# Second layers of all experts cast once, DRAM to DRAM, ahead of a routed mixture of experts

### What is the reference?

```python
x = x + attn(layernorm(x))          # 8 sequences x 2048 tokens x 1024, float32
# mixture of experts: E = 16, TOP_K = 2, DFF = 512, two shared experts (fused width 1024)
logits = xf @ gate_w.T
_, topk_idx = jax.lax.top_k(logits + expert_bias, 2)
topk_w = take(sigmoid(logits), topk_idx); topk_w /= topk_w.sum(-1) + 1e-10
for e in range(16):
    h = silu(xf @ w1[e].T + b1[e]) * (xf @ w3[e].T + b3[e])
    y = y + gatew[:, e:e + 1] * (h @ w2[e].T + b2[e])      # w2[e]: 1024 x 512
hs = silu(xf @ sw1.T + sb1) * (xf @ sw3.T + sb3)
y = y + hs @ sw2.T + sb2
return x + y
```

### Which lines change?

Ahead of the shared casts GpSimd issues 32 plain DMAs, two for each expert, that read w2 as float32 and write it as bf16 into a new DRAM tensor. The routed gathers of w2 read that tensor, so they no longer cast; they wait once for all 32. The gathers of w13 are as before.

```diff
+    w2_bf = nc.dram_tensor("w2_bf", [NE * 128, 4096], BF16, kind="Internal").ap()
...
+        def cast_ahead(x):
+            for q in range(2):
+                e.dma_start(out=w2_bf[x * 128:(x + 1) * 128, q * 2048:(q + 1) * 2048],
+                            in_=W["w2"][x * 128:(x + 1) * 128, q * 2048:(q + 1) * 2048]
+                            ).then_inc(landed("ahead"), 16)
+
         def cast_shared(half):
...
+        for x in range(NE):
+            cast_ahead(x)
         e.wait_ge(*pe.of("pv", 11))
         cast_shared(0)
...
         def gather_output(s):
             b, lane = block_of(s), s % LANES
-            e.indirect_dma_start(out=W2[lane], out_offset=None, in_=W["w2"],
+            e.indirect_dma_start(out=W2[lane], out_offset=None, in_=w2_bf,
...
         e.wait_ge(*dve.of("widx"))
+        e.wait_ge(landed("ahead"), 32 * NE)
         e.wait_ge(*pe.of("sh3", 0, 3, 3))
         gather_hidden(0)
         gather_output(0)
```

### What does the profiler show before the change?

How to read it: one execution, slowest core, us unless ns; L and a number is a source line. 1 busy time by engine, 2 the same in 40 slices (tenths; PEclk the granted TensorE clock), 3 DMA queues, 4 the chain that set the end, 5 groups by cost and what they waited for, 6 DMA issues and landing times.

```text
span 951.6 us, 16577 instructions; the slowest of 8 cores (920.9 to 951.6 us)
## 1 busy us (share of the span) xinstructions
PE 733.9 (77%) x6036; PEld 441.8 (46%) x6036; DVE 392.2 (41%) x762; ACT 247.6 (26%) x507; POOL 185.5 (19%) x190
## 2 busy tenths in 40 slices
PE   0567999998999999978755753877597695668894
PEld 0332333344454444457634643755486574653331
DVE  3856543458454762222221311322233132232788
ACT  1567323454524211222211211221132131120000
POOL 0000000000000002132321411433244242113452
PEclk9879999999999999997877967988799798788998
DMA  8860000002166002996999899689938979797997
GB/s 260 219 111 1 1 14 1 1 12 56 40 129 121 2 3 45 176 170 154 189 198 194 152 221 177 145 200 193 195 105 193 213 142 193 176 224 184 281 372 322
DMA packets 37694, 137.68 MB, mean 145 GB/s; under 512 B 13756, under 2 KB 13884, under 8 KB 32624
## 3 DMA queue, kind: packets, MB, share of 16 engines
q0 software_dynamic: 22720, 89.22, 50.0%
q1 hardware_dynamic: 10224, 32.73, 9.4%
q10 hardware_dynamic: 4672, 14.68, 4.5%
HBM read 356.02 MB, written 37.22 MB: 413 GB/s over the span
## 4 chain that ended last, share of the span: by engine, by line
PE 52%; DMA 31%; DVE 8%; issue 5%; ACT 2%; POOL 0%; SPq 0%; DVEq 0%; ACTq 0%; POOLq 0%
DMA warena<-w,hbuf 19%; PE psA L511 8%; PE psB L511 7%; DMA fmA<-w,hbuf 5%; PE psG L511 4%; DMA stage<-L_ffn_sb 3%; PE psH L511 3%; PE psD L511 3%; PE psE L530 2%; PE psC L523 2%; DMA fmA<-y_dr,hbuf 2%; PE psD L524 2%; PE psF L659 2%; PE psH L524 2%; PE psF L523 2%
## 5 line engine op out<-in xcount | busy, mean ns | idle before, releaser
L511 PE MATMUL psA<-hbuf,warena 128*128 128x128 bf16 x512 | 40.1, 251 | 61.0 <-DMA warena<-w,hbuf 59.4
L511 PE MATMUL psB<-hbuf,warena 128*128 128x128 bf16 x992 | 66.1, 228 | 23.4 <-DMA warena<-w,hbuf 22.8
L511 PE MATMUL psG<-hbuf,fmA 128*128 128x128 bf16 x512 | 40.8, 252 | 44.6 <-DMA fmA<-w,hbuf 43.2
L511 PEld LDWEIGHTS psB<-hbuf,warena 128*128 128x128 bf16 x992 | 62.0, 103 | 28.1 <-issue 25.3
L511 PEld LDWEIGHTS psA<-hbuf,warena 128*128 128x128 bf16 x512 | 38.2, 115 | 66.3 <-issue 64.4
L511 PEld LDWEIGHTS psG<-hbuf,fmA 128*128 128x128 bf16 x512 | 38.4, 116 | 49.9 <-issue 47.8
L1419 DVE SCALAR_TENSOR_TENSOR hbuf<-psB,hbuf 128x128 bf16<-128x128 f32 x32 | 9.8, 346 | 119.1 <-PE psB L511 107.8
L402 POOL DMA_INDIRECT stage<-ln_dr,hbuf x24 | 24.1, 1005 | 164.7 <-PE psE L530 104.6
L1419 DVE SCALAR_TENSOR_TENSOR hbuf<-psA,hbuf 128x128 bf16<-128x128 f32 x32 | 9.7, 346 | 107.0 <-PE psA L511 98.2
L530 PE MATMUL psE<-idbf,stage 128*128 128x128 bf16 x304 | 28.2, 244 | 32.0 <-DVE stage L1089 31.3
L389 POOL DMA_DIRECT2D warena<-sw x2 | 1.1, 531 | 253.9 <-PE psE L530 253.9
(11 more groups left out here) (382 smaller groups left out, 1720.7 us busy)
## 6 DMA issues: line engine op xcount, KB each, us to landing
y_dr<-hbuf SPq DMA_DIRECT2D x16, 512.0 KB
y_dr<-pPT SPq DMA_DIRECT2D x16, 512.0 KB
out<-xres ACTq DMA_DIRECT2D x16, 512.0 KB
y_dr<-scr SPq DMA_DIRECT2D x15, 512.0 KB
warena<-sw POOLq DMA_DIRECT2D x3, 2048.0 KB, 18.3
xres<-x_in ACTq DMA_DIRECT2D x4, 1024.0 KB, 15.9
xres<-x_in SPq DMA_DIRECT2D x4, 1024.0 KB, 24.6
warena<-wv POOLq DMA_DIRECT2D x1, 2048.0 KB, 17.3
```

What stands on the lines that cost most here:

```text
L511: m = e.matmul(ps, l, r, start=first and i == 0, stop=final and i == n - 1)
```

### How fast was the old version?

| | before |
|---|---|
| median of 3 runs (lowest to highest) | 955.67 us (954.13 to 1019.58) |
| the profiled execution's own time | 953.44 us |
| its span, slowest core (all cores) | 951.6 us (920.9 to 951.6) |
| PE busy | 733.9 us, 77% |
| DVE, ACT, POOL busy | 392.2, 247.6, 185.5 us |
| DMA | 137.68 MB, mean 145 GB/s |
| chain that ended last | PE 52%, DMA 31%, DVE 8% |
| granted clock, slowest core | 0.902 |

### What did the forecast say?

The prediction took DMA transfers to set the routed stage's pace (engines 0.97 busy), with TensorE waiting for w13 gathers. Seventeen w2 loads shortened from 5.5 to 3.3 us, the copy costing nothing: 955.7 - 38 = 918 us, range 893 to 942.

### Faster or slower?

Faster: a run takes 2.7% less time than it did.

| | before | after |
|---|---|---|
| median of 4 runs each | 954.9 us | 929.35 us |
| ratio, with 95% interval | | 0.973 (0.967 to 0.980) |
| the profiled execution's own time | 953.44 us | 925.0 us |
| its span, slowest core | 951.6 us | 923.2 us |
| mean span of the 8 cores | 937.5 us | 911.1 us |

The kernel is faster by 25.6 us.

A forecast was written before the change was run, and what follows sets the result against it.

The forecast's parts named there:

- TensorE's 103 us of waits can take all of it: Routed stage: TensorE's waits for w13 gathers, 59.4 and 43.2 us in two buffers, can absorb the whole 38 us saving.
- from 5.5 to 3.3 us: Routed stage: queue time of one 1.05 MB w2 gather before and after; 17 of them give back 38 us.
- The 190 GB/s: Write rate read from a routed stretch full of casting gathers, used to price w2 gathers and the copy (88 us).
- all float32 to float32: Last stretch, taken as free of casts: 283 GB/s at a DMA share of 0.88, so about 320 at full.
- fewer waits hold the clock a little better: Routed stage: a small extra gain from TensorE's clock, given no size in the forecast.
- ends near 155 us: Before the shared casts: the 16.8 MB copy takes 88 us from about 66 us, ending long before 262 us.
- a copy that lasts until 330 us: Slower case: shared casts queue behind the copy, shared weights some 65 us late, about 985 us; slower by over 2%: 0.06.
- the time in which GpSimd issues the 32 copies: Ahead of the shared casts: about 17 us of issues while GpSimd has nothing else to do, so off the path.

### Why was the prediction right, with two terms off that cancelled in part?

**The main cause.** The routed stage is paced by expert gathers in one queue, and the w2 gathers now read half the bytes. That took 56.6 us off the DMA engines' busy time in the stage (mean of the cores, 428.1 to 371.5), of which 28.4 us came off the stage (480.8 to 452.4). The kernel went from 954.9 to 929.35 us. That the reads do it is shown by a kernel without any copy, whose w2 gathers fetched half as many float32 columns: equal reads, half the writes, the cast kept, and 927.84 us, with 372.0 us of DMA busy time in the stage. That the copy itself neither helps nor hurts the time is shown by the kernel with the copy but float32 gathers: 956.29 us, beside 957.28 us for the kernel before.

**The time.** Forecast were 918 us and a saving of 38 us; measured 929.35 us and 25.6 us, inside the range of 893 to 942. Direction and place were right. The size was too large by half (38 for 25.6), and its two terms were off in opposite directions. That they cancelled in part was luck. With the relief right (56.6 us) and all of it counted the forecast would have been 899 us; with 38 us of relief and half of it counted, 937 us. The range was wide enough for either.

**Step that failed: "TensorE's 103 us of waits can take all of it".** (The 103 us were two of three rows; the third, of 22.8 us, was left out, which changes nothing here.) The forecast counted every microsecond of relieved queue as a microsecond of time, because the DMA engines were busy nearly all the stage and TensorE's waits were longer than the relief. Only half counted: 56.6 us of relief gave 28.4 us of stage. A lane can't load its next expert until TensorE has finished with the lane's w13 buffer, so when the queue gets faster it also gets empty: the DMA engines' idle time in the stage rose from 52.8 to 80.9 us. TensorE waits for w13 (111.0 us before, 97.0 after), hardly for w2 itself (3.8 us before), and a shorter w2 load shortens the wait for w13 only if it stands ahead of a w13 load. When about the same relief was taken from the w13 gathers (three quarters of their columns fetched, no copy), 49.7 us of queue gave 45.3 us of stage and 908.1 us in all. When every w2 gather but the first of each lane was left out, 99.3 us gave 49.4 us and 903.6 us in all: half once more. So 0.50 is the worth of w2 traffic in this order of issue, and not an accident of one run. That the position in the queue is the reason was not tried by moving a gather; it rests on this comparison, on single waits (a lone w13 load took 18.77 us after and 19.87 us before; 15.98 us when w13 was cut), and on the cores: the four with most w2 loads just ahead of w13 loads became shorter by 32 us, the three with fewest by 21 us, while with w13 cut it was 44 and 50 us.

**Term that was mis-sized: a w2 gather goes "from 5.5 to 3.3 us".** Leaving w2 out shows at most 7.2 us for the float32 load, and the change took 3.4 us off each of some 16.6 loads, so at most 3.8 us are left; the forecast took off 2.2. The 190 GB/s that it took for a casting gather came from a stretch that also held y stores and token gathers, which don't cast. Without any cast under way the kernel before wrote 307 GB/s at a DMA share of 0.88, from 870 us to 952 us of its span; a w2 load of 1.05 MB in 7.2 us is 146 GB/s. The stretch from 850 us that the forecast took for a gather without cast, "all float32 to float32", still held the cast of the shared second layer, which landed near 867 us; that changes its 3.3 us to about 3.0. This error made the forecast too small, the step above too large: 17 x 2.2 = 38 was forecast, 16.6 x 3.4 x 0.50 = 28 happened in the stage.

**Put at nothing:** that "fewer waits hold the clock a little better". The mean granted clock in the stage rose from 0.863 to 0.877, and TensorE's busy time there fell by about 4 of the 28.4 us.

**Step that failed without cost: the copy "ends near 155 us".** It ran at 110 to 115 GB/s, with the DMA engines at a share of 1.00, and its last DMA landed some 168 us after issue, near 223 us on the slowest core. A row on the page before had the right price: a cast of shared weights, 2,048 KB written, lands after 18.3 us, which is 115 GB/s, and 16.8 MB at that rate are 146 us. The rate of a mixed stretch was used in its place. It still ended before the shared cast at about 262 us that comes next in the queue, so the attention part grew by only 1.3 us (mean of the cores). The way in which the kernel could have become slower, a copy that lasts until 330 us, was therefore nearer than the forecast thought: some 40 us of slack were left, not 107.

**Rightly put aside:** the time in which GpSimd issues the 32 copies, 17.68 us in a stretch in which it had nothing else to do. The kernel with the copy, but float32 gathers, was no slower than the one before.

### What carries over to other kernels?

A busy share of 0.97 and long waits for a transfer don't mean that every microsecond of transfer saved is a microsecond of time: ask whether the transfer you relieve is the one that is waited for or stands ahead of it in its queue, and when its buffer comes free; here 50% of the relief arrived for the second weight and 91% for the first. Price a transfer from a row in which it runs alone, not from the mean rate of a mixed stretch. Idle DMA time ahead of a stage can hold a DRAM to DRAM cast for free, but check its end against the next transfer that needs the same queue. Here the copy kept the DMA engines busy for some 155 us to save 56.6 us of them later: it pays only because the first were idle.

### What did the runs show of the hardware?

- A casting gather is paid by the bytes it reads: w2 gathers of 2,048 float32 columns and of 4,096 bf16 columns gave the same DMA time (372.0 and 371.5 us busy in the stage).
- The DRAM to DRAM cast wrote 108 to 115 GB/s a core, with all 8 cores at it, and so read 216 to 230 GB/s. A cast from DRAM into SBUF goes at that rate too, from issue to landing (2,048 KB written in 18.3 us). But the DMA engines were busy for only 0.78 of the 19 us around that cast (262 to 281 us of the kernel before), other transfers included, and for 1.00 of the copy. In DMA time the copy took some 155 us for 16.8 MB, 9.7 us for each 1.05 MB, where a w2 gather of the same bytes into SBUF took at most 7.2 us. What makes the copy dearer isn't shown.
- TensorE's mean granted clock in the routed stage rose as its idle time there fell: 0.863 at 131.0 us idle before, 0.877 at 106.7 us after.
- The Trainium skill, "DMA: Bandwidth & Descriptors", section "Where 436 GB/s comes from", puts the DRAM side at about 358 GB/s for each core when both cores of a DRAM stack stream. The copy's reads and writes together are 324 to 345 GB/s, near that figure; but no run here varied the load on the DRAM, so these runs don't show that this limit is what bound the copy.
- The same page, section "SWDGE vs HWDGE vs iDMA", says that a DMA that casts can be issued by GpSimd only. This kernel keeps to it: copy, shared casts and gathers all stand in GpSimd's queue, which is why the end of the copy matters to the shared casts behind it. No run here tried another queue.
